# PSUM dealt anew: one ring of four banks in ScalarE's order, one ring of three for VectorE

**Profile.** One profiled execution on the slowest core, in us unless ns is written; L12 is line 12 of the kernel. 1 busy time (PEld: TensorE's weight loads), 2 busy tenths in 40 slices (PEclk: granted clock), 3 DMA queues, 4 the chain that ended last, 5 costly groups with the idle time before them and its releaser, 6 DMA issues. The chain is left out here.

```text
span 885.7 us, 13161 instructions
## 1 busy us (share of the span) xinstructions
PE 751.5 (85%) x4755; PEld 310.5 (35%) x4755; DVE 712.2 (80%) x1256; ACT 529.2 (60%) x1033; POOL 184.2 (21%) x267
## 2 busy tenths in 40 slices
PE   5199999989999888999988989888769988966878
PEld 4021332222323222232222222221255656745666
DVE  6699779999878999977999999980066769857766
ACT  3202788888878888877888888887731221020132
POOL 3210143000044100034100000016023424443200
PEclk9655999999999999999999999998977999977999
DMA  8415330420202212203040000000000000000001
GB/s 301 145 39 186 106 37 2 54 91 1 75 12 27 30 28 87 76 0 38 2 56 1 2 1 1 1 2 1 1 1 0 1 1 1 0 1 0 1 0 48
DMA packets 26620, 32.33 MB, mean 37 GB/s; under 512 B 4013, under 2 KB 23482, under 8 KB 26554
## 3 DMA queue, kind: packets, MB, share of 16 engines
q1 hardware_dynamic: 26392, 31.47, 13.8%
q10 hardware_dynamic: 162, 0.00, 0.0%
HBM read 22.15 MB, written 1.05 MB: 26 GB/s over the span
## 5 line engine op out<-in xcount | busy, mean ns | idle before, releaser
L880 DVE TENSOR_REDUCE max_part<-p_ring 128x1 f32<-128x512 f32 x768 | 469.4, 682 | 35.8 <-PE p_ring L663 32.0
L819 ACT ACTIVATE probs<-p_sc 128x512 f32<-128x512 f32 (+1 forms) x832 | 434.9, 600 | 73.9 <-PE p_sc L695 72.9
L695 PE MATMUL p_sc<-q_t,k_t 51*128 51x512 bf16 (+1 forms) x832 | 251.2, 387 | 55.0 <-ACT probs L819 53.8
L663 PE MATMUL p_ring<-k_t,q_t 48*128 48x512 bf16 (+1 forms) x1024 | 265.1, 351 | 6.8 <-DMA k_t<-k_part 5.4
L717 PE MATMUL p_pv<-probs,v_aug 128*32 128x512 f32 (+1 forms) x1664 | 224.2, 611 | 0.1
L695 PEld LDWEIGHTS p_sc<-q_t,k_t 51*128 51x128 bf16 (+1 forms) x832 | 64.6, 95 | 340.2 <-ACT probs L819 282.1
L663 PEld LDWEIGHTS p_ring<-k_t,q_t 48*128 48x128 bf16 x1024 | 70.1, 95 | 38.9 <-DVE max_part L880 24.4
L502 POOL TENSOR_TENSOR max_split<-neg_max,zeros 128x16 bf16<-128x16 f32 x16 | 3.5, 220 | 281.4 <-DVE neg_max L890 281.4
L717 PEld LDWEIGHTS p_pv<-probs,v_aug 128*32 128x32 f32 (+1 forms) x1664 | 32.9, 108 | 47.8 <-issue 41.9
L900 DVE RECIPROCAL row_sum<-p_ring 128x16 f32<-128x16 f32 x16 | 4.1, 258 | 55.7 <-PE p_ring L728 55.7
L1515 DVE TENSOR_TENSOR_SCAN states<-w_all,states,kv_in 128x256 f32<-128x256 f32 x64 | 48.6, 830 | 0.3
(11 more groups left out here) (167 smaller groups left out, 714.4 us busy)
## 6 DMA issues: line engine op xcount, KB each, us to landing
mask<-in_mask_Bx1xSxS_ff_dram SPq DMA_DIRECT2D x4, 1601.0 KB, 9.4
ctx_nat<-in_ctx_dram SPq DMA_DIRECT2D x12, 512.0 KB, 6.1
k_t<-k_part SPq DMA_DIRECT2D x36, 100.1 KB
q_t<-q_part SPq DMA_DIRECT2D x48, 64.0 KB
probs<-in_mask_Bx1xSxS_ff_dram SPq DMA_DIRECT2D x1, 1601.0 KB, 18.5
w_nat<-in_mask_Bx1xSxS_ff_dram SPq DMA_DIRECT2D x1, 1601.0 KB, 21.6
k_t<-k_part SPq DMA_DIRECT2D x48, 25.0 KB
x_bat<-in_x_dram SPq DMA_DIRECT2D x4, 256.0 KB, 2.7
```

The source lines that it names most:

```text
L663: mm = pe.matmul(out[:, at:at + s1 - s0], q_t[rows, batch % 2, u, h, lt * P:(lt + 1) * P], k_t[rows, batch % 2, u, s0:s1], start=True, sto ...
L695: mm = pe.matmul(out, k_t[rows, batch % 2, u, t * P:t * P + r], q_t[rows, batch % 2, u, heads, :], start=True, stop=not masked)
L819: act.activation(probs[0:r, t_buf(u, t), score_tile(j), :], p_sc[0:r, e % SCORE_BUFFERS, :], ACT.Exp).then_inc(exp_done, 1)
L880: ins = dve.tensor_reduce(max_part[:, lt, half, hh, k:k + 1], sc, AX.X, ALU.max)
```

**Timings so far.**

| | before |
|---|---|
| median of 3 runs | 884.33 us (884.27 to 886.43) |
| profiled execution | 887.41 us, span 885.7 us |
| TensorE busy | 751.5 us (85%) |
| VectorE busy | 712.2 us (80%) |
| ScalarE busy | 529.2 us (60%) |
| row maxima (L880) x768 | 469.4 us busy, 35.8 us idle before them |
| exponentials (L819) x832 | 434.9 us busy, 73.9 us idle before them |
| scores for them (L695) x832 | 251.2 us busy, 55.0 us idle before them |
| value products (L717) x1664 | 224.2 us busy, 0.1 us idle before them |

**Computes.**

```python
q = hidden_state @ Wq + bq
k = encoder_hidden_state @ Wk + bk
v = encoder_hidden_state @ Wv + bv
...
scores = jnp.einsum('bkgld,bksd->bkgls', q, k) * scale
scores = scores + encoder_attention_mask[:, :, None, :, :]
attn = jax.nn.softmax(scores, axis=-1)
out = jnp.einsum('bkgls,bksd->bkgld', attn, v)
```

**Modification.** Scores for the exponentials, prep steps and turned maxima now take their banks from one ring of four, in the order in which TensorE writes them. Row maxima, turned outputs and the mask count take theirs from a ring of three. A bank is waited for by its last user in the same ring. In ScalarE's list of work, the prep steps are moved back by 1.5 places, as the exponentials already were.

```diff
@@ -36,7 +36,7 @@
 
 
 FULL_CHUNKS, SHORT = S // BANK, S % BANK
-RING, SCORE_BUFFERS = 4, 3
+RING, SCORE_RING = 3, 4
 A_PER_UNIT = LT * 2 * (GROUPS * FULL_CHUNKS + 1)
 E_PER_TILE = 4
 E_PER_UNIT = E_PER_TILE * ST
@@ -144,17 +144,19 @@
 
     def sorted_with(lag_of, lag):
 
-        return [item for _, item in sorted(((at + lag * (item[0] == lag_of), item) for at, item in items), key=lambda x: x[0])]
-
-    return first, sorted_with(None, 0), sorted_with("exp", EXP_LAG), sorted_with("max", MAX_LAG)
+        return [item for _, item in sorted(((at + lag * (item[0] in lag_of), item) for at, item in items), key=lambda x: x[0])]
+
+    return first, sorted_with((), 0), sorted_with(("exp", "prep"), EXP_LAG), sorted_with(("max",), MAX_LAG)
 
 
 FIRST, STEADY, STEADY_ACT, STEADY_DVE = order()
 FIRST_POOL = [item for item in FIRST if item[0] == "split" and item[3][0] == "kv" and item[3][1] // 5 not in DVE_ROUNDS]
 FIRST_DVE = [item for item in FIRST if item not in FIRST_POOL]
 STEADY_POOL = [item for item in STEADY if item[0] in ("split_max", "v_copy", "split")]
-USERS = [item for item in FIRST + STEADY if item[0] in ("prep", "max", "turn", "normal", "mask_count")]
-SLOT_OF = {item: n for n, item in enumerate(USERS)}
+RING_USERS = [item for item in FIRST + STEADY if item[0] in ("max", "normal", "mask_count")]
+SCORE_USERS = [item for item in FIRST + STEADY if item[0] in ("exp", "prep", "turn")]
+RING_SLOT = {item: n for n, item in enumerate(RING_USERS)}
+SCORE_SLOT = {item: n for n, item in enumerate(SCORE_USERS)}
 
 
 def rows_of(tile):
@@ -302,7 +304,7 @@
                       held["w_nat"][:].rearrange("p n j c -> p (n j c)")[:, 0:LT * S].rearrange("p (t s) -> p t s", t=LT)]
 
         p_ring = psum("p_ring", [P, RING, BANK], F32)
-        p_sc = psum("p_sc", [P, SCORE_BUFFERS, BANK], F32)
+        p_sc = psum("p_sc", [P, SCORE_RING, BANK], F32)
         p_pv = psum("p_pv", [P, BANK], F32)
 
         def max_chunk(g, n):
@@ -318,7 +320,9 @@
 
         def slot(*item):
 
-            return p_ring[:, SLOT_OF[item] % RING, :]
+            if item in RING_SLOT:
+                return p_ring[:, RING_SLOT[item] % RING, :]
+            return p_sc[:, SCORE_SLOT[item] % SCORE_RING, :]
 
         def score_tile(j):
 
@@ -587,19 +591,26 @@
 
                 def next_slot(*item):
 
-                    here = SLOT_OF[item]
-                    if here >= RING:
-                        kind, b, u, n = USERS[here - RING]
-                        if kind == "max":
-                            pe.wait_ge(max_done, A_PER_UNIT * (UNITS * b + u) + n + 1)
-                        elif kind == "turn":
-                            pe.wait_ge(max_copied, UNITS * b + u + 1)
-                        elif kind == "normal":
-                            pe.wait_ge(o_done, UNITS * b + u + 1)
-                        elif kind == "mask_count":
-                            pe.wait_ge(mask_flagged, 1)
-                        else:
-                            pe.wait_ge(prep_done, len(PREP) * b + n + 1)
+                    if item in RING_SLOT:
+                        here = RING_SLOT[item]
+                        if here >= RING:
+                            kind, b, u, n = RING_USERS[here - RING]
+                            if kind == "max":
+                                pe.wait_ge(max_done, A_PER_UNIT * (UNITS * b + u) + n + 1)
+                            elif kind == "normal":
+                                pe.wait_ge(o_done, UNITS * b + u + 1)
+                            else:
+                                pe.wait_ge(mask_flagged, 1)
+                    else:
+                        here = SCORE_SLOT[item]
+                        if here >= SCORE_RING:
+                            kind, b, u, n = SCORE_USERS[here - SCORE_RING]
+                            if kind == "exp":
+                                pe.wait_ge(exp_done, E_PER_UNIT * (UNITS * b + u) + E_PER_TILE * n[0] + n[1] + 1)
+                            elif kind == "turn":
+                                pe.wait_ge(max_copied, UNITS * b + u + 1)
+                            else:
+                                pe.wait_ge(prep_done, len(PREP) * b + n + 1)
                     return slot(*item)
 
                 def prep(batch, n):
@@ -689,9 +700,7 @@
                     heads = slice(2 * (j // 2), 2 * (j // 2) + 2)
                     if t == 0 and j == 0:
                         pe.wait_ge(max_placed, 32 * (UNITS * batch + u + 1))
-                    if e >= SCORE_BUFFERS:
-                        pe.wait_ge(exp_done, e - SCORE_BUFFERS + 1)
-                    out = p_sc[0:r, e % SCORE_BUFFERS, :]
+                    out = next_slot("exp", batch, u, (t, j))[0:r, :]
                     mm = pe.matmul(out, k_t[rows, batch % 2, u, t * P:t * P + r], q_t[rows, batch % 2, u, heads, :], start=True, stop=not masked)
                     if masked:
                         for h in range(2):
@@ -816,7 +825,7 @@
                     if j == 0 and (batch or u or t > 1):
 
                         act.wait_ge(pv_done, ST * (UNITS * batch + u) + t - 1)
-                    act.activation(probs[0:r, t_buf(u, t), score_tile(j), :], p_sc[0:r, e % SCORE_BUFFERS, :], ACT.Exp).then_inc(exp_done, 1)
+                    act.activation(probs[0:r, t_buf(u, t), score_tile(j), :], slot("exp", batch, u, (t, j))[0:r, :], ACT.Exp).then_inc(exp_done, 1)
 
                 for kind, batch, u, n in FIRST + STEADY_ACT:
                     g = UNITS * batch + u
```

**After the run.** Slower: a run takes 2.2% more time than it did.

| | before | after |
|---|---|---|
| median | 885.38 us (884.27 to 887.79, 4 runs) | 906.74 us (899.05 to 908.44, 4 runs) |
| ratio, 95% interval | | 1.0221 (1.0156 to 1.0285) |
| profiled execution | 887.41 us, span 885.7 us | 908.44 us, span 906.7 us |
| TensorE busy | 751.5 us (85%) | 796.9 us (88%) |

The change made the kernel about 2.2% slower by the ratio; the medians are 2.4% apart. One later run, of the kernel with the tail held, took 926.3 us at a mean granted clock of 0.904, where its other three took 904.6 to 906.1 us, and its ratio leaves it out. Source lines of the changed part have moved by 9 to 11: L880 is now L889, L819 is L828, L695 is L704, L663 is L674, L717 is L726. First the costliest groups on the page of the changed kernel (busy us, mean ns of one | idle before, releaser).

A forecast was written before the change was run, and what follows sets the result against it. Between prep steps VectorE's row maxima set the pace, 2.41 us per tile; the change closes a 2.51 us loop through VectorE. 884 + 14 (loop) - 6 (tail 5, prep steps 1) = 892 us, range 879 to 903 us.

The forecast's parts named there:

- a loop that three banks for the row maxima close: Row maxima: a tile's fourth chunk waits for its first maximum; 2.51 us per tile against 2.41, possibly 2.45.
- the term put on that loop: 15 units of 13 tiles, maxima beside exponentials: 195 times 0.04 to 0.10, 8 to 20 us more, 14 likely.
- The gain in the tail: Some 16 tiles behind the last maximum: four banks let ScalarE run at 2.06 us instead of 2.39, about 5 us less.
- The projection steps' new place in ScalarE's order: Prep steps that ScalarE takes after the pending exponential: perhaps 1 us less, since TensorE bounds those tiles.
- The strongest way to a faster kernel: Value products issue early, VectorE never dry between prep steps, ScalarE's idle time returns: near 875 us; faster by over 0.3%: 0.18.

The follow-up runs named there:

- the kernel with the tail held: Changed kernel, but in the last unit the scores wait as if there were only three score banks; 906.01 us, ratio 1.0223.
- the kernels with whole maxima: All kernels but the changed one whose 48 wide row maxima per unit read 416 of 512 columns; that one took 881.39 us.

**Why the prediction was wrong in its size.**

The change gave the attention scores a fourth PSUM bank and took one from the row maxima. The forecast was slower, 892 us within 879 to 903; it came out slower, at 906.7 us, outside that range.

**The main cause is a loop that three banks for the row maxima close, and the prediction named it.** Before the change VectorE took four maxima, one tile's share, back to back in 2.41 us. With three banks the fourth chunk of a tile waits for the tile's first maximum, the value products wait behind that chunk in TensorE's order, and the next tile's first maximum waits for both. The prediction summed this loop to 2.51 us, and the changed kernel's tiles took 2.52 us; the 15 units that run maxima beside exponentials took 21.6 us more. Two runs show that this is what binds. With each maximum made 0.10 us shorter, the tile fell by 0.10 us (2.42 us) with both engines still waiting in it. With four banks for the maxima and three for the scores, units without projection steps fell from 33.6 to 32.4 us (32.1 before the change), and the 0.3 us that stayed stand where the turned maxima wait for a score bank.

**The step that failed is the size of the term put on that loop, 14 us.** The prediction had 0.10 us more per tile from its sum (2.51 against 2.41), but allowed that the value products might issue earlier behind a late chunk, and took 0.04 to 0.10 us times 195 tiles, "14 likely". They did not issue earlier: they came 0.32 us behind the chunk, as before the change. Units without projection steps grew by 1.5 us, 0.12 us per tile, since the step that normalises the output had to wait longer as well (0.81 us against 0.34). Units with projection steps were taken to grow by as much; they grew by 1.1 us each, which held roughly.

**The gain in the tail was real, and larger.** Forecast: 5 us less behind the last maximum, by 2.06 us per tile instead of 2.39. Measured: 1.96 us per tile and 9.0 us less. The 2.06 us are the length of four exponentials, the last one counted with its whole record of 0.60 us; they start 0.49 us apart, so four of an unbroken stream take 1.96 us. Some 6.7 us of the gain are the bank (with four banks for the maxima and three for the scores, all else as changed, the tail took 42.6 us). The other 2.3 us separate that tail from the one before the change, 44.8 us, in which the clock had dropped once, for 6.8 us.

**A term was missing.** The second layer, whose code is the same, was put at no change. It took 7.4 us more in the profiled executions (253.5 us against 246.1), with 14 us more at the 1.2 GHz clock; VectorE, ScalarE and GpSimd had the same busy time in it. The Trainium skill, TensorE: Matmul & The Clock Gate, section Terms, puts the penalty at about the throttled time multiplied by the share of the clock that is lost; by that, 14 us at half speed are an estimate of 7 us, and the trace agrees with its 7.4 us. With the scores of the last unit held back as if they had three banks, the second layer took 246.8 us and the kernel still 906.0 us. So in the profiled executions TensorE's clock took back most of what the tail had gained; why the clock was lower there stays open.

Neither miss leaves the range by itself: 7.6 us more on the loop, or 7.4 us more in the second layer, each make 892 into less than 900 us. It took both, although the tail gave 4 us more than forecast.

**The projection steps' new place in ScalarE's order** was forecast at 1 us less. With their old place restored, units with projection steps took 39.2 and 40.1 us against 39.2 and 40.3: it was worth nothing.

**The strongest way to a faster kernel**, that VectorE never runs dry and the kernel ends near 875 us, did not happen: VectorE ran dry once in every tile, for 0.12 us.

Put together from the profiles: +1.0 (start) + 21.6 (15 units) - 9.0 (tail) + 7.4 (second layer) = +21.0 us. The start is not explained; among the kernels with whole maxima it varied by 1.7 us.

**What to carry to other kernels.**

Here a bank moved from one ring to another did not remove a wait, it picked the engine through which the same loop closes. Write the loop of each ring down as a sum (reader's instruction, release, the producer's work that stands in order between two uses of the bank, fill) and compare it with the bottleneck engine's own time per turn; the bank belongs to the ring whose sum stands further above. Before the change the loop through ScalarE, 2.39 us, was no longer than VectorE's own 2.41 us, so opening it could give little where the maxima run. When the sum comes from rows, use it as it is: 0.1 us per turn is small, but 195 turns made it 2% of the kernel.

A ring shared between a steady stream and occasional slow users wants a spare bank: with three banks for scores, turned maxima and projection steps the units with projection steps were 1.3 and 2.6 us longer than with the dealing before. And the stretches behind a change are to be compared too, not only the changed one: here one with the same code took 7.4 us more.

**What the runs showed of the hardware that was not expected.**

An exponential of 128x512 has a record of 0.60 us, but in a row of 40 they took 19.63 us, 0.49 us each, and within a tile of four they start as close; maxima with a record of 0.68 us start 0.60 us apart. What waits for a bank waits for the record (0.68 us and 0.05 to release in the loop above), while an unbroken stream goes by the spacing. TensorE's profile was 94 to 95% busy in the middle of the changed kernel against 90% before, at a slower pace of work: the fourth chunk of a tile and the fourth score both started at 310.45 us before, and at 323.46 and 322.96 us after, so they no longer share their time in the records. That this is the whole of the difference was not tested. And between runs of the same changed kernel the spans mostly went with the granted clock, from 897.3 us at a mean of 0.934 to 906.7 us at 0.928.
